# A feed-forward tail: inputs of three sequences prepared beside the last sequence's end, and tile loops written out

## What was changed

For the tiles of the first three sequences (EARLY), variance and norm are worked out during units 5 to 8 of the last sequence, by Ln and Exp in place of a square root and a reciprocal; their centring, maxima and quantisation factors are placed on VectorE ahead of the last sequence's additions to `h`. The last sequence's tiles (LATE) follow on their own. The norm weights are loaded during unit 10 of the last sequence, and `f_x` lies at another place in the arena. The loops over sequences are written out: 16 tiles in a row, the table for SiLU loaded once, the filler operations (`held`) and the drains between tiles left out.

```diff
@@ buffers and banks @@
+        EARLY, LATE = slice(0, (SEQS - 1) * TT), slice((SEQS - 1) * TT, SEQS * TT)
+        X_BANKS = ((0, 1), (3, 4), (5, 6), (0, 1))
+        def up_bank(k, half):
+            return 2 * ((k + 1) % TT) + half
@@ sync @@
-            sp.wait_ge(s("m_out_done"), 2 * SEQS)
+            sp.wait_ge(s("m_c_done"), NC * ((SEQS - 1) * NS + 10))
+            sp.wait_ge(s("m_b_done"), NC * ((SEQS - 1) * NS + 10))
             load(f_g1[:, :], ...)
@@ gpsimd @@
-            with pool.Fori(0, SEQS) as b:
-                for j in range(TT):
-                    pool.wait_ge(s("f_y_ready"), TT * b + j + 1)
-                    held()
-                    g.tensor_tensor(tile_of(f_yg, b, j), f_y[:, j, :], f_g2, ALU.mult).then_inc(s("f_yg_ready"), 1)
+            for k in range(TILES_F):
+                pool.wait_ge(s("f_y_ready"), k + 1)
+                g.tensor_tensor(f_yg[:, k, :], f_y[:, k % TT, :], f_g2, ALU.mult).then_inc(s("f_yg_ready"), 1)
@@ scalar @@
+            def ffn_deviations(phase, js):
+                act.wait_ge(s("f_stats"), phase + 1)
+                A(f_root[:, js], f_mv[:, js, 1], ACT.Ln, bias=eps5)
+                act.drain()
+                A(f_rstd[:, js], f_root[:, js], ACT.Exp, scale=-0.5).then_inc(s("f_root1"), 1)
...
+                if b == SEQS - 1 and n == 6:
+                    ffn_deviations(0, EARLY)
+                if b == SEQS - 1 and n == 8:
+                    ffn_roots(0, EARLY)
...
-            with act.Fori(0, SEQS) as b:
-                nc.scalar.preload_act_table_set("silu_and_others")
-                silu_gate(b, 0)
-                for j in range(1, TT):
-                    silu_gate(b, j)
-                    square(b, j - 1)
-                square(b, TT - 1)
-                act.drain()
+            round_x(0)
+            round_x(1)
+            ffn_deviations(1, LATE)
+            round_x(2)
+            ffn_roots(1, LATE)
+            round_x(3)
+            nc.scalar.preload_act_table_set("silu_and_others")
+            silu_gate(0)
+            for k in range(1, TILES_F):
+                silu_gate(k)
+                square_y(k - 1)
+            square_y(TILES_F - 1)
+            act.drain()
@@ vector @@
+                if n == 5 and b == SEQS - 1:
+                    dve.drain().then_inc(s("f_stats"), 1)
+                if n == 7 and b == SEQS - 1:
+                    ffn_mean_squares(0, EARLY)
...
             ffn_weights()
+            centred(EARLY)
+            x_factors(0, EARLY)
             for half in range(2):
                 add_out(SEQS - 1, half)
             ffn_stats(SEQS - 1)
             dve.drain().then_inc(s("f_stats"), 1)
...
-            for b in range(1, SEQS):
-                clip_x(b)
-                copy_xT(b - 1)
-            copy_xT(SEQS - 1)
-            dve.drain().then_inc(s("f_bank_free"), TT)
+            centred(LATE)
+            clip_x(0)
+            clip_x(1)
+            ffn_mean_squares(1, LATE)
+            copy_xT(0)
+            clip_x(2)
+            copy_xT(1)
+            x_factors(1, LATE)
+            copy_xT(2)
+            clip_x(3)
...
-                v.scalar_tensor_tensor(f_y[:, j, :], bank(2 * j), f_dq[:, ds(b * TT + j, 1)], f_s[:, j, :], ALU.mult, ALU.mult)
-                dve.drain().then_inc(s("f_y_ready"), 1)
-                dve.drain().then_inc(s("f_bank_free"), 1)
+                v.scalar_tensor_tensor(f_y[:, k % TT, :], bank(up_bank(k, 0)), f_dq[:, k:k + 1], f_s[:, k % TT, :], ALU.mult, ALU.mult).then_inc(s("f_y_ready"), 1)
...
+            gate_up(0)
+            copy_xT(3)
+            for k in range(1, TILES_F):
+                gate_up(k)
+                largest(k - 1)
+            largest(TILES_F - 1)
...
-            with dve.Fori(0, SEQS - 1) as b:
-                finish(b, True)
-            finish(SEQS - 1, False)
+            for k in range(TILES_F):
+                copy_yT(k)
+                if k + TT < TILES_F:
+                    clip(k + TT)
+                if k > 0:
+                    add_down(k - 1)
+            add_down(TILES_F - 1)
@@ tensor @@
-            pe.wait_ge(s("f_xT_ready"), SEQS)
-            with pe.Fori(0, SEQS) as b:
+            for b in range(SEQS - 1):
+                turn_quantised(b)
+            pe.wait_ge(s("f_wT_ready"), 1)
+            for k in range(TT - 1):
+                up(k)
+            turn_quantised(SEQS - 1)
+            for k in range(TT - 1, TILES_F):
+                up(k)
+            turn_y(0)
+            for k in range(1, TILES_F):
+                turn_y(k)
+                down(k - 1)
+            down(TILES_F - 1)
```

More of the change, by code:

```diff
@@ L140, in build_program @@
         f_w2T = part([P, HID // P, DM], bf16)
+        f_col = part([P, 16, SEQS * TT])
+        f_root, f_rstd, f_ms, f_rms, f_fac, f_am, f_qs, f_dq, f_ss, f_am2, f_rms2, f_qs2, f_dq2, f_root3 = (f_col[:, i, :] for i in range(14))
         f_first = at[0]
@@ L146, in build_program @@
         at[0] = f_first
+        f_yg = part([P, SEQS * TT, HID])
+        yg_end = at[0]
+        at[0] = f_first + 2 * TT * HID
         f_x = part([P, SEQS * TT, DM])
[L148 to L151, removed]
+        assert at[0] <= yg_end
+        at[0] = yg_end
         f_g1 = part([P, DM])
@@ L157, in build_program @@
         f_yT = part([P, TT, HID], bf16)
-        f_col = part([P, 16, SEQS * TT])
-        f_root, f_rstd, f_ms, f_rms, f_fac, f_am, f_qs, f_dq, f_ss, f_am2, f_rms2, f_qs2, f_dq2, f_root3 = (f_col[:, i, :] for i in range(14))
         assert at[0] <= ARENA
@@ L200, in build_program @@
         winv = sb("winv", [P, 2], f32)
-        scratch = sb("scratch", [P, 64], f32)
-        column = [-1]
         consts = sb("consts", [P, 5], f32)
@@ L260, in c_tile @@
             return MIX_TILES + (NC + c) * NS + n
+        EARLY, LATE = slice(0, (SEQS - 1) * TT), slice((SEQS - 1) * TT, SEQS * TT)
+        TILES_F = SEQS * TT
+        X_BANKS = ((0, 1), (3, 4), (5, 6), (0, 1))
+        def up_bank(k, half):
+            return 2 * ((k + 1) % TT) + half
         U_BANKS, DTP_BANKS, HLN_BANKS, OUT_BANKS, RES_BANKS = (3, 5, 2), (7, 6, 4), (3, 6), (7, 4), (2, 5)
@@ L408, in _ @@
             load(f_w2, t["ffn_out"], "f_w_loaded")
-            sp.wait_ge(s("m_out_done"), 2 * SEQS)
+            sp.wait_ge(s("m_c_done"), NC * ((SEQS - 1) * NS + 10))
+            sp.wait_ge(s("m_b_done"), NC * ((SEQS - 1) * NS + 10))
             load(f_g1[:, :], t["L0_ffn_g_in"].rearrange("(o k) -> o k", o=1).to_broadcast([P, DM]), "f_loaded")
             load(f_g2[:, :], t["L0_ffn_g_out"].rearrange("(o k) -> o k", o=1).to_broadcast([P, HID]), "f_loaded")
-            with sp.Fori(0, SEQS) as b:
+            for b in range(SEQS):
                 sp.wait_ge(s("f_h_added"), b + 1)
-                sp.dma_start(out[ds(b, 1)].rearrange("b (j p) k -> p (b j) k", p=P), h[:, ds(b * TT, TT), :]).then_inc(s("stored"), 16)
+                sp.dma_start(out[b].rearrange("(j p) k -> p j k", p=P), h[:, b * TT:(b + 1) * TT, :]).then_inc(s("stored"), 16)
             sp.wait_ge(s("stored"), 16 * SEQS)
@@ L423, in _ @@
             g = nc.gpsimd
-            def held():
-                column[0] += 1
-                g.tensor_tensor(scratch[:, column[0]:column[0] + 1], consts[:, 0:1], consts[:, 0:1], ALU.mult)
             g.memset(ident[:, :], 0.0)
@@ L574, in _ @@
             A = nc.scalar.activation
-            def held():
-                column[0] += 1
-                A(scratch[:, column[0]:column[0] + 1], consts[:, 0:1], ACT.Copy)
             xn = tokbuf
@@ L959, in copy_b, with ffn_roots @@
                 A(b_m[:, c, :], m_b_bank(i), ACT.Copy, scale=rmax[:, tile:tile + 1]).then_inc(s("m_b_copied"), 1)
+            def ffn_deviations(phase, js):
[3 more added lines that the diff above has]
+                A(f_rstd[:, js], f_root[:, js], ACT.Exp, scale=-0.5).then_inc(s("f_root1"), 1)
+            def ffn_roots(phase, js):
+                act.wait_ge(s("f_ms_ready"), phase + 1)
+                A(f_root[:, js], f_ms[:, js], ACT.Ln, bias=eps6)
+                act.drain()
+                A(f_rms[:, js], f_root[:, js], ACT.Exp, scale=-0.5).then_inc(s("f_root2"), 1)
             def early(b, n):
@@ L1060, in _ @@
             A(f_w2T[:, :, :], f_w2, ACT.Identity, bias=unround).then_inc(s("f_wT_ready"), 1)
[L1063 to L1067, removed]
-            with act.Fori(0, SEQS) as b:
-                for j in range(TT):
-                    fx = f_x[:, ds(b * TT + j, 1), :].rearrange("p a k -> p (a k)")
-                    last = A(fx, fx, ACT.Identity, scale=f_qs[:, ds(b * TT + j, 1)], bias=toround)
-                last.then_inc(s("f_x_rounded"), 1)
@@ L1075, in silu_gate, with round_x @@
[L1075 to L1085, removed]
-                nc.scalar.preload_act_table_set("silu_and_others")
-                silu_gate(b, 0)
-                for j in range(1, TT):
-                    silu_gate(b, j)
-                    square(b, j - 1)
-                square(b, TT - 1)
```

(161 more changed lines are left out.)

4 lines of the change are left out of this document (removed).

## The program it belongs to

```python
def rmsnorm(x, g):
    return x * rsqrt(mean(x * x, -1) + 1e-6) * g
def activation_quant(x):
    scale = 127.0 / maximum(max(abs(x), -1), 1e-5)
    return clip(round(x * scale), -128, 127) / scale
def weight_quant(w):
    scale = 1.0 / maximum(mean(abs(w)), 1e-5)
    return clip(round(w * scale), -1, 1) / scale
def bitlinear(x, w, g):
    return einsum('bsd,od->bso', activation_quant(rmsnorm(x, g)), weight_quant(w))
def ffn(x):                               # x = layernorm(h), 192 columns
    up, gate = split(bitlinear(x, w_in, g_in), 2)     # 512 columns each
    return bitlinear(silu(gate) * up, w_out, g_out)
h = h + ffn(layernorm(h))
```

## The kernel as it stood

| what | before |
|---|---|
| time, median of 3 runs (lowest to highest) | 1578.68 us (1577.88 to 1580.3) |
| the profiled execution's own time / its span | 1579.07 us / 1577.3 us |
| busy share PE, DVE, ACT, POOL | 78%, 83%, 63%, 73% |
| granted TensorE clock, 1430 to 1460 us (mixer) | 1.00 of full |
| granted clock, 1487 to 1508 us (FFN inputs) | 0.60 |
| granted clock, 1508 to 1541 us (up and gate) | 0.69 |
| granted clock, 1541 to 1578 us (down) | 0.73 |
| PE, DVE, ACT, POOL busy of the 33 us from 1508 to 1541 | 21.16, 18.61, 25.21, 18.75 us |
| first clip of the down stage, end of the last add to `h` | 1549.23, 1574.06 us |

### One profiled run, no edit

The page is one execution under the profiler, slowest core; times in us unless marked ns, Lnnn a source line. Parts: engine busy times, 40 slices in busy tenths (PEclk is TensorE's granted clock), DMA queues, the critical chain, the costliest instruction groups (busy, mean ns, idle before and its releaser), DMA issues. The chain is left out here.

```text
span 1577.3 us, 14596 instructions
## 1 busy us (share of the span) xinstructions
PE 1223.5 (78%) x4109; PEld 561.6 (36%) x4136; DVE 1316.5 (83%) x1416; ACT 995.7 (63%) x1714; POOL 1158.2 (73%) x620
## 2 busy tenths in 40 slices
PE   4786878768787687876767776789998989899364
PEld 1333324333243332422334222335343534444323
DVE  2888889888898888988999887798789788888657
ACT  4786676866768667685665655655676565557174
POOL 6879698796987969879783554687689669888141
PEclk9889899898998989989889898899999999899677
DMA  5321021220212102121101121100000000010001
GB/s 86 137 91 57 22 82 63 91 78 21 80 67 99 58 21 81 67 91 60 68 2 39 41 63 57 41 21 0 1 0 1 1 1 0 1 31 1 10 0 40
DMA packets 22843, 69.82 MB, mean 44 GB/s; under 512 B 4296, under 2 KB 8464, under 8 KB 18576
## 3 DMA queue, kind: packets, MB, share of 16 engines
q1 hardware_dynamic: 22000, 67.38, 12.5%
q0 software_dynamic: 768, 1.57, 0.8%
HBM read 67.11 MB, written 1.84 MB: 44 GB/s over the span
## 5 line engine op out<-in xcount | busy, mean ns | idle before, releaser
L508 POOL TENSOR_TENSOR dbu<-xdt,decay 128x512 f32<-128x512 f32 x192 | 250.3, 1315 | 143.0 <-ACT decay L959 141.9
L683 ACT ACTIVATE ps<-delta,tok_par 128x512 f32<-128x512 f32 x384 | 257.0, 684 | 141.0 <-DVE decay L1176 92.1
L467 POOL TENSOR_TENSOR dbu<-xdt,arena 128x1536 f32<-128x1536 f32 x85 | 300.4, 3535 | 0.2 <-issue 0.2
L1687 PE MATMUL ps<-arena,ident 128*128 128x512 f32 x512 | 271.5, 657 | 7.0 <-DVE arena L1181 6.9
L1385 DVE TENSOR_TENSOR_SCAN hs<-ps,dbu 128x512 f32<-128x512 f32 x192 | 228.0, 1210 | 11.1 <-ACT ps L951 8.4
L951 ACT ACTIVATE ps<-delta,mix_par 128x512 f32<-128x512 f32 x192 | 131.8, 687 | 116.4 <-DVE hs L1385 103.6
L959 ACT ACTIVATE decay<-ps,rmax 128x512 f32<-128x512 f32 x192 | 130.5, 680 | 93.3 <-PE ps L1820 88.9
L1176 DVE TENSOR_TENSOR_SCAN hs<-ps,dbu 128x512 f32<-128x512 f32 x129 | 148.9, 1203 | 12.2 <-ACT ps L683 11.7
L1176 DVE TENSOR_TENSOR_SCAN decay<-ps,dbu 128x512 f32<-128x512 f32 x129 | 149.0, 1203 | 9.4 <-ACT ps L683 7.4
L1687 PEld LDWEIGHTS ps<-arena,ident 128*128 128x128 f32 x512 | 104.1, 207 | 124.5 <-issue 115.0
L467 POOL TENSOR_TENSOR decay<-xdt,arena 128x1536 f32<-128x1536 f32 x42 | 147.7, 3516 | 0.0
(11 more groups left out here) (311 smaller groups left out, 2831.2 us busy)
## 6 DMA issues: line engine op xcount, KB each, us to landing
arena<-b_scratch SPq DMA_DIRECT2D x32, 1024.0 KB, 4.7
wstage<-in_mix_pieces SPq DMA_DIRECT2D x35, 384.0 KB, 3.1
wstage<-in_mix_pieces SPq DMA_DIRECT2D x8, 768.0 KB, 4.3
arena<-in_mix_pieces SPq DMA_DIRECT2D x8, 768.0 KB, 4.5
out<-h SPq DMA_DIRECT2D x4, 384.0 KB, 2.6
arena<-in_L_tok_in_proj_w SPq DMA_DIRECT2D x2, 576.0 KB, 5.6
xdt<-in_mix_pieces SPq DMA_DIRECT2D x1, 768.0 KB, 6.4
arena<-in_ffn_in SPq DMA_DIRECT2D x1, 768.0 KB, 5.5
```

Source lines behind the costliest of these rows:

```text
L467: g.tensor_tensor(dbu_slot(i), xdt_t, row.to_broadcast([P, NC, T]), ALU.mult).then_inc(s("dbu_done"), 1)
L508: g.tensor_tensor(dbu[:, u % 2, c, :], xdt_m[:, c, :], b_m[:, c, :], ALU.mult).then_inc(s("m_dbu_done"), 1)
L683: A(bank(decay_bank(n, c)), delta2[:, it % 2, c, :], ACT.Exp, scale=A_tok[:, it // SEQS, c, n:n + 1]).then_inc(s("decay_ready"), 1)
L1687: last = mm(bank(c), ident[:, :], prod[:, n % 2, c, :], start=False, stop=n == NS - 1)
```

## Expected

In the last 110 us no engine is full; a chain of short operations handing tiles between engines sets the time. 1578.7 - 9 (inputs) - 8.5 (gate) - 2 (down) + 0.5 (small operations) gives about 1559.5 us, range 1552 to 1567.

## Measured

Run time went down by 1.7%.

| what | before | after |
|---|---|---|
| time, median of 4 runs (lowest to highest) | 1578.74 us (1577.88 to 1580.3) | 1551.68 us (1551.61 to 1553.16) |
| ratio after / before, 95% interval | | 0.983 (0.9813 to 0.9847) |
| the profiled execution's own time / its span | 1579.07 / 1577.3 us | 1553.16 / 1551.3 us |

A forecast was written before the change was run, and what follows sets the result against it.

The forecast's parts named there:

- The wait is filled: Input preparation: 6.7 us of centring and maxima plus 1.6 us of factors fill VectorE's 7.35 us wait; about 9 us won.
- The last copy of turned tiles: Start of gate stage: this copy, now standing behind the first gating, gives back 0.7 us of the input gain.
- the ring of multiply, maximum and next gating: Gate stage: GpSimd multiply, VectorE maximum, next gating remain, about 1.6 us a tile, some 28 us with its ends.
- the gate stage's term: Gate stage, 36.7 us before: loses table loads, pipeline refill, fillers and drains, leaving some 28 us; 8.5 us won.
- the allowance for small operations: Last sequence's loop: the small operations placed inside it cost 0.5 us or nothing, following work those engines wait for anyway.
- What the drains cost: Gate stage: drains cost 0.43 us a tile, which the change removes.
- The table loads: Gate stage: three table loads of 1.28 us each disappear, with the refill of the pipeline around them.
- The way to slower: Written-out code, four times as long, issues with gaps: 1 us on each of 32 tile steps, about 1591 us; slower 0.02.
- The clock: Gate stage: TensorE's low clock would not exceed the estimated 1.6 us a tile, some 28 us with its ends.
- The down stage: Last stage: keeps its operations and loses three loop edges, about 2 us won.

## Review

### Why the prediction was right about the direction and too small

**The main cause.** Two things of nearly equal size, in series, made the kernel 26.0 us shorter from trace to trace: the first SiLU came 11.2 us earlier, because most of the input preparation now fills a wait, and the gate stage took 11.9 us less, because its tiles run in one written-out row. The gate stage here is the stretch from the first SiLU to the last quantisation factors, and the input stretch ahead of it starts at a small reciprocal of the weights on VectorE. Moving only the preparation of twelve tiles back behind the last additions to `h` cost 7.4 us of the input stretch (37.12 against 29.74 us). Dividing the gate stage into four passes again, with their table loads, drains and filler operations, lengthened it from 24.81 to 33.75 us, and loops around three of the four passes to 36.27, against 36.72 us before. The down stage gave 2.8 us.

**The wait is filled: right, with small errors.** The prediction put 6.7 us of centring and maxima and 1.6 us of factors into VectorE's wait of 7.35 us, and the additions to `h` 1.2 us later. The trace has 6.6 and about 1.3 us, and 0.65 us later. The first SiLU was placed near 1500 and came at 1498.63. The last copy of turned tiles, now behind the first gating, was to give back 0.7 us; GpSimd idles 0.52 us ahead of the second multiply while VectorE makes that copy, against 0.20 later in the stage.

**The gate stage: the mechanism was right, its rate was mis-sized, and this is the step that failed.** The prediction named the ring of multiply, maximum and next gating as what is left, at 1.6 us a tile, 28 us in all and 8.5 us won. The ring is what is left, but a tile takes 1.365 us: multiply 1.27, then 0.03 us to the maximum, 0.61 to the gating, 0.74 of gating and 0.08 to the multiply make 2.73 us for the two tiles of one turn. The prediction shows no working for its 1.6 us, so where it allowed 0.47 us too much a turn stays open. The rate before was no measure of the ring: inside a pass a tile took 1.77 us, and VectorE's own sequence set that, 1.17 us from a gating to the maximum behind it and 0.60 to the next gating, while GpSimd waited 0.33 to 0.36 us a tile. Without drains and loop that sequence needs 1.26 us a tile, and the ring became the limit. At 16 tiles the error of 0.24 us is 3.8 us; the stage's ends took 3.0 us where 2.4 were left for them, the copy among them, so the stage lasted 24.8 us and not 28. In the sum the gate stage's term is 3.4 us short, of the 7.9 us by which the forecast gain was too small. The rest is the inputs (2.2 us, of which 0.7 is the copy, which falls into the gate stage by the marks), the down stage (0.8), the allowance for small operations (0.5) and the 1.1 us by which medians and profiled spans differ, less 0.2 us of rounding in the sum. All terms erred to the same side, and the time lies 0.3 us outside the range.

**What the drains cost: partly wrong.** The prediction charged the drains with 0.43 us of idle time a tile. With the drains alone put back, VectorE took 0.25 us more from a gating to the maximum behind it (0.91 against 0.66 us). A tile took only 0.15 us more, because VectorE had 0.1 us a tile to spare in the ring, and the stage 2.9 us more, of which 0.5 us is one single gap. With the passes as hardware loops, their offsets taken from registers, the same distance grew by another 0.22 us, to 1.13; before it was 1.17. The idle time that the profile put to "issue" had two causes of about the same size, the drains and the loop.

**The table loads: right in part.** Four passes with a load each made the stage 6.3 us longer, four passes with a single load 3.7 us. So three loads were worth 2.6 us, 0.84 of 1.28 us each, and the larger share of a pass's edge, 1.25 us, was the refill of the pipeline, which the prediction had named beside them. The Trainium skill, page "ScalarE: Activation LUTs", section "What ACT_TABLE_LOAD costs", gives about 1283 ns for the load and 2.66 us with its drain for a switch to another set. The load's row agrees, 1.28 us; no 2.66 us is seen at these edges, where the same set is loaded again.

**The small operations inside the mixer: free.** The prediction allowed 0.5 us. The weights' reciprocal starts at 1468.90 us before and 1468.89 after, and the Ln and Exp among the last sequence's units brought no table load of their own.

**The way to slower did not occur.** It was that written-out code issues with gaps, 1 us a tile. From the second gating to the last, VectorE runs gatings and maxima with 0.59 to 0.88 us from start to start, and no row of it shows idle time. The Trainium skill, page "Runtime: NRT & Kernel Launch", section "Instruction fetch mechanics", says that the cost of crossing from one 16 KiB block of code to the next is mostly hidden; this trace agrees, as no such gap stands in these rows. With the drains put back one gap of 0.66 us showed, once in 16 tiles.

**The clock: the sentence on it was wrong, though the time did not show it.** The prediction said that TensorE's low clock would not exceed the ring. Before, 16 of the up matmuls from 1520.93 us on took 6.88 us and 16 from 1530.10 on 6.79, with 0.52 and 0.56 of the clock granted, mostly 1.2 GHz: 1.70 us a tile and more, which is above 1.6 and above 1.365. After, the clock was granted and four up matmuls, one tile, took 1.04 us. That was luck: the prediction had not counted on the higher clock. By an estimate from those rows, TensorE at 1.2 GHz would have held the written-out stage to about 1.7 us a tile; no run shows it. The windows view of the gate stage, first before and then after (busy time and count of PE, PEld, DVE, ACT, POOL, then granted clock, DMA share, GB/s):

```profile
1509.90:1546.60 36.70, 19.95 (x60) 6.54 (x57) 22.24 (x33) 29.24 (x85) 22.48 (x32) 0.65 0.00 0
```

```profile
1498.60:1523.40 24.80, 13.75 (x61) 5.04 (x59) 22.05 (x33) 22.20 (x51) 20.26 (x16) 0.95 0.00 1
```

After, the granted clock is 0.95 over the stage: 1.00 (2.4 GHz) in every stretch read up to 1518 us, and 0.75 from there to its end, when no up matmul was left. Before, it was 1.00 to 1516 us too and had fallen to 0.50 (1.2 GHz) by 1518. With the stage put back in four passes the clock decided nothing: with one table load, a pass took 6.7 us with 1.00 of the clock granted, and the next 6.7 us with 0.54. What the passes cost is therefore not the clock's doing.

**The down stage: a little more than forecast.** Three loop edges were put at 2 us. Two pass starts before, by VectorE's copy of a turned tile:

```profile
1558.32 0.69 DVE L1594 TENSOR_SCALAR arena<-ps 128x512 bf16<-128x512 f32 x1 [0.51 <-PE ps L2028]
...
1564.12 0.69 DVE L1594 TENSOR_SCALAR arena<-ps 128x512 bf16<-128x512 f32 x1 [0.49 <-PE ps L2028]
```

and the copies of the tiles in the same places after:

```profile
1533.69 0.69 DVE L1602 TENSOR_SCALAR arena<-ps 128x512 bf16<-128x512 f32 x1
...
1538.73 0.68 DVE L1602 TENSOR_SCALAR arena<-ps 128x512 bf16<-128x512 f32 x1
```

Four tiles take 5.04 us after and 5.80 before: VectorE no longer waits for TensorE at a pass's start. From the first clip to the end of the last addition the stage takes 22.44 us after, against 24.83 before. No run undid the down stage alone, so that reading rests on the traces.

**What stays open.** How the 3.9 us of the input path that remain with the early place undone divide between the rounding beside the centring, the fewer copies ahead of the first SiLU and the Ln and Exp was not tried. The fillers were run only together with the rest: passes, loads, drains and fillers together cost 8.9 us, passes with loads 6.3 and drains 2.9 alone. Those two already make 9.2, so the costs overlap, and the fillers' share cannot be read off by subtraction. Why TensorE's clock stayed up in the gate stage after was not tried either.

### What to carry to other kernels

Look for a wait on a busy engine and ask which later work does not depend on what it waits for: here 7.9 us of VectorE's work moved into a wait of 7.35 us, and its place there was worth 7.4. When a short stage is a ring of handoffs, add up its operations and handoffs from rows, and beside it each engine's own sequence, with and without the gaps that drains, loops and pass edges put there. Before, VectorE's sequence was the limit (1.77 us a tile), after, the ring (1.365), and a drain that costs 0.25 us on its engine shows only as far as it exceeds what that engine has to spare. An edge of a pass costs its refill (1.25 us here) even when nothing is loaded, so running tiles in one row is worth more than the table loads that it saves.

### What the runs showed of the hardware that was not expected

- A hardware loop over four tiles, with offsets and semaphore counts from registers on VectorE, ScalarE and GpSimd, cost 0.83 us a pass against the same operations written out, most of it between tiles and not only at the branch: 0.39 against 0.17 us of idle time ahead of a maximum, 0.18 us at the pass's edge.
- Two drains behind an operation of 0.74 us put the next one 0.25 us later (0.91 against 0.66 us from start to start). The idle time that the profile shows for it is 0.17 us, since without drains the operations overlap. In the loop before, the profile put 0.43 us there to "issue".
- Between GpSimd and VectorE, one operation ends and the waiting one starts within 0.03 to 0.08 us.
- Without a wait in between, VectorE's operations of 0.67 to 0.75 us in the gate stage start 0.59 to 0.67 us apart, so busy times of single rows add up to more than the stretch.
